# Weights loaded and placed inside the attention stage, and attention's calls in another order

## The edit

The tiles and semaphores for the weights of the factorisation and the MLP move into `FactorWeights` and `MlpWeights`, made ahead of the three blocks, so that they live through all. Their loads are issued by SP in attention's setup, behind the ones rows. VectorE's placing and splitting become `place_factor_weights` and `split_mlp_weights`, called by `late` between attention's steps 32 and 33, on VectorE alone. The setups of `nnmf` and `token_mlp` lose these parts. Their arithmetic is the same. `wraw`, `whi` and `wlo`, which lay in the tiles `nl` and `nh`, get tiles of their own. All lists of attention's calls, except SP's, are written anew. The diff, cut: in the four pairs of lists the order of engines is GpSimd, ScalarE, VectorE, TensorE.

```diff
+def split_mlp_weights(e, mw):
+    e.memset(mw.mean_w[:, :, :], 0.0).then_inc(mw.prepared, 1)
+    e.memset(mw.pick[:, :, :], 0.0).then_inc(mw.prepared, 1)
+    e.memset(mw.eps_c[:, :], 1e-5).then_inc(mw.prepared, 1)
+    e.wait_ge(mw.prepared, 3)
+    for u in range(UNITS):
+        e.memset(mw.mean_w[:, u, 32 * u:32 * u + 32], 1.0 / CH)
+        e.memset(mw.pick[32 * u:32 * u + 1, u, :], 1.0).then_inc(mw.prepared, 1)
+    e.wait_ge(mw.loaded, 16 * 8)
+    e.tensor_scalar(mw.w1g[:, :], mw.w1r[:, :], mw.g2c[:, :], None, ALU.mult).then_inc(mw.prepared, 1)
+    e.wait_ge(mw.prepared, 8)
+    e.tensor_copy(mw.w1[0][:, :], mw.w1g[:, :]).then_inc(mw.prepared, 1)
+    e.tensor_copy(mw.w2[0][:, :, :], mw.w2r[:, :, :]).then_inc(mw.prepared, 1)
+    e.wait_ge(mw.prepared, 10)
+    e.tensor_tensor(mw.w1[1][:, :], mw.w1g[:, :], mw.w1[0][:, :], ALU.subtract).then_inc(mw.prepared, 1)
+    e.tensor_tensor(mw.w2[1][:, :, :], mw.w2r[:, :, :], mw.w2[0][:, :, :], ALU.subtract).then_inc(mw.prepared, 1)
+    e.wait_ge(mw.prepared, 12)
...
+def load_factor_weights(e, fw, Wc):
+    e.wait_ge(fw.zeroed, 1)
+    for g in range(GROUPS):
+        e.dma_start(fw.wraw[0:16, g, :, 0:3, :], Wc[16 * g:16 * g + 16]).then_inc(fw.w_loaded, 16)
+    e.wait_ge(fw.w_loaded, 16 * GROUPS)
+    rows = lambda p, y: fw.wraw[p:p + 16, :, :, y:y + 3, :].rearrange("p g c s x -> p (g c) (s x)")
+    for x in range(PX):
+        for y in range(PY):
+            if (x, y) != (0, 0):
+                e.dma_start(rows(32 * x + 16 * y, y), rows(0, 0)).then_inc(fw.w_loaded, 16)
+
+
+def place_factor_weights(e, fw):
+    e.memset(fw.w1[:, :, :, :, :, :].bitcast(F32), 0.0)
+    e.wait_ge(fw.w_loaded, 16 * (GROUPS + PX * PY - 1))
...
+    e.wait_ge(fw.w_placed, 48)
...
 def nnmf(nc, fw, x_dram, h_dram):
-            sp.wait_ge(zeroed, 1)
-            for g in range(GROUPS):
-                sp.dma_start(wraw[0:16, g, :, 0:3, :], Wc[16 * g:16 * g + 16]).then_inc(w_loaded, 16)
...
-            dve.memset(wraw[:, :, :, :, :], 0.0).then_inc(zeroed, 1)
-            dve.memset(w1[:, :, :, :, :, :].bitcast(F32), 0.0)
...
-            pe.wait_ge(w_placed, 48)
             pe.wait_ge(id_done, 1)
...
-        def images(e, step):
+        def images(e, step, late=None):
...
+                if n == NIMG and late:
+                    late(e)
...
+            load_factor_weights(e, fw, Wc)
+            load_mlp_weights(e, mw, *mlp_in)
             images(e, step)
...
-                i0, i1, i2, i3 = (image(n, p, t, 0), image(n, p, t, 1), image(n, p, t, 2), image(n, p, t, 3),)
-                hidden_low(i3, 3); x1_low(i2, 0); hidden_low(i3, 4); x1_low(i2, 1); hidden_low(i3, 5); e_low(i1, 0)
-                e_low(i1, 1); hidden_low(i2, 0); hidden_low(i2, 1); e_low(i1, 2); hidden_low(i2, 2); e_low(i1, 3); a_low(i1, 0)
-                a_low(i1, 1); a_low(i1, 2); x_low(i0); a_low(i1, 3)
+                i0, i1, i2, i3, = image(n, p, t, 0), image(n, p, t, 1), image(n, p, t, 2), image(n, p, t, 3)
+                hidden_low(i3, 2); a_low(i2, 2); a_low(i2, 3); x1_low(i2, 0); x1_low(i2, 1); hidden_low(i3, 3); hidden_low(i3, 4)
+                e_low(i1, 0); hidden_low(i3, 5); e_low(i1, 1); hidden_low(i2, 0); e_low(i1, 2); a_low(i1, 0); e_low(i1, 3); a_low(i1, 1)
+                x_low(i0); hidden_low(i2, 1)
...
-                i0, i1, i2 = (image(n, p, t, 0), image(n, p, t, 1), image(n, p, t, 2),)
-                x_high(i0); a_high(i1, 3); square(i2, 0); relu(i2, 4); x1_high(i1, 0); x1_high(i1, 1); log_var(i2, 0)
-                inv_root(i2, 0); relu(i2, 5); spread(i0, 0); k_exp(i0); spread(i0, 1); q_exp(i0, 0); relu(i1, 0); e_high(i0, 0)
-                q_exp(i0, 1); log_x(i2, 0); square(i2, 1); e_high(i0, 1); inv_x(i2, 0); relu(i1, 1); log_e(i0, 0); inv_e(i0, 0)
-                q_exp(i0, 2); e_high(i0, 2); log_e(i0, 1); inv_e(i0, 1); q_exp(i0, 3); e_high(i0, 3); log_var(i2, 1)
-                inv_root(i2, 1); relu(i1, 2); log_e(i0, 2); inv_e(i0, 2); a_high(i0, 0); a_high(i0, 1); log_x(i2, 1)
-                relu(i1, 3); inv_x(i2, 1); log_e(i0, 3); inv_e(i0, 3); a_high(i0, 2)
+                i0, i1, i2, i3, = image(n, p, t, 0), image(n, p, t, 1), image(n, p, t, 2), image(n, p, t, 3)
+                log_x(i3, 0); x_high(i0); q_exp(i1, 3); e_high(i1, 3); a_high(i1, 0); a_high(i1, 1); relu(i2, 1); inv_x(i3, 0)
+                log_e(i1, 2); inv_e(i1, 2); relu(i2, 2); square(i3, 1); log_var(i3, 1); inv_root(i3, 1); log_e(i1, 3); a_high(i1, 2)
+                inv_e(i1, 3); x1_high(i1, 0); a_high(i1, 3); x1_high(i1, 1); relu(i2, 3); relu(i2, 4); k_exp(i0); spread(i0, 0)
+                log_x(i3, 1); square(i2, 0); spread(i0, 1); log_var(i2, 0); inv_x(i3, 1); relu(i2, 5); inv_root(i2, 0); q_exp(i0, 0)
+                e_high(i0, 0); q_exp(i0, 1); e_high(i0, 1); log_e(i0, 0); q_exp(i0, 2); inv_e(i0, 0); relu(i1, 0); log_e(i0, 1)
+                e_high(i0, 2); inv_e(i0, 1)
...
+            e.memset(fw.wraw[:, :, :, :, :], 0.0).then_inc(fw.zeroed, 1)
...
-                i0, i1, i2, i3 = (image(n, p, t, 0), image(n, p, t, 1), image(n, p, t, 2), image(n, p, t, 3),)
-                refine_e(i1, 2); scale(i3, 1); affine(i3, 1); floor(i3, 1); x2_make(i2, 0); attended(i1, 2); hidden_high(i2, 3)
-                divide(i3, 0); sum_clamp(i3, 1); back_e(i1, 3); refine_e(i1, 3); attended(i1, 3); back_x(i3, 1); x1_make(i1, 0)
-                x1_make(i1, 1); hidden_high(i2, 4); var_a(i2, 0); var_b(i2, 0); k_max(i0); refine_root(i2, 0); q_max(i0, 0)
-                hidden_high(i2, 5); k_negate(i0); k_copy(i0); refine_x(i3, 1); scale(i2, 0); affine(i2, 0); q_max(i0, 1)
-                floor(i2, 0); k_place(i0); divide(i3, 1); k_inv(i0); context_scale(i0); block_diag(i0); x2_make(i2, 1)
-                sum_clamp(i2, 0); back_x(i2, 0); refine_x(i2, 0); back_e(i0, 0); hidden_high(i1, 0); refine_e(i0, 0)
-                hidden_high(i1, 1); attended(i0, 0); back_e(i0, 1); refine_e(i0, 1); hidden_high(i1, 2); attended(i0, 1)
-                var_a(i2, 1); var_b(i2, 1); refine_root(i2, 1); back_e(i0, 2)
-            images(e, step)
+                i0, i1, i2, i3, = image(n, p, t, 0), image(n, p, t, 1), image(n, p, t, 2), image(n, p, t, 3)
+                affine(i3, 1); x1_make(i1, 1); k_max(i0); floor(i3, 1); k_negate(i0); hidden_high(i2, 3); q_max(i0, 0); k_copy(i0)
+                divide(i3, 0); hidden_high(i2, 4); sum_clamp(i3, 1); q_max(i0, 1); k_place(i0); k_inv(i0); back_x(i3, 1); var_a(i2, 0)
+                refine_x(i3, 1); var_b(i2, 0); context_scale(i0); refine_root(i2, 0); block_diag(i0); divide(i3, 1); hidden_high(i2, 5)
+                scale(i2, 0); back_e(i0, 0); refine_e(i0, 0); affine(i2, 0); attended(i0, 0); floor(i2, 0); hidden_high(i1, 0)
+                back_e(i0, 1); x2_make(i2, 1); refine_e(i0, 1); attended(i0, 1); sum_clamp(i2, 0); hidden_high(i1, 1); back_e(i0, 2)
+                x1_make(i0, 0); refine_e(i0, 2); hidden_high(i1, 2); attended(i0, 2); back_e(i0, 3); var_a(i2, 1); var_b(i2, 1)
+                back_x(i2, 0); refine_e(i0, 3); attended(i0, 3); refine_root(i2, 1); scale(i2, 1); refine_x(i2, 0); x2_make(i1, 0)
+            def late(e):
+                place_factor_weights(e, fw)
+                split_mlp_weights(e, mw)
+            images(e, step, late)
...
-                i0, i1, i2 = (image(n, p, t, 0), image(n, p, t, 1), image(n, p, t, 2),)
-                project(i1, 0); conv(i2, 4, 2); centring(i2, 0); conv(i2, 5, 0); project(i1, 1); variance(i2, 0); conv(i2, 5, 1)
-                keys(i0); conv(i2, 5, 2); q_rows(i0, 0); conv(i1, 0, 0); q_rows(i0, 1); conv(i1, 0, 1); mlp_out(i2, 1)
-                k_turn(i0); conv(i1, 0, 2); x_sum(i2, 0); q_cols(i0, 0); conv(i1, 1, 0); context(i0); q_cols(i0, 1)
-                conv(i1, 1, 1); q_cols(i0, 2); centring(i2, 1); conv(i1, 1, 2); e_sum(i0, 0); conv(i1, 2, 0); q_cols(i0, 3)
-                variance(i2, 1); conv(i1, 2, 1); e_sum(i0, 1); conv(i1, 2, 2); mix(i0, 0); conv(i1, 3, 0); mix(i0, 1)
-                conv(i1, 3, 1); e_sum(i0, 2); conv(i1, 3, 2); mix(i0, 2); conv(i1, 4, 0); mlp_out(i1, 0); e_sum(i0, 3)
-                conv(i1, 4, 1); x_sum(i2, 1); mix(i0, 3)
+                i0, i1, i2, i3, = image(n, p, t, 0), image(n, p, t, 1), image(n, p, t, 2), image(n, p, t, 3)
+                variance(i3, 0); conv(i2, 0, 1); q_cols(i1, 0); q_cols(i1, 1); context(i1); q_cols(i1, 2); conv(i2, 0, 2); conv(i2, 1, 0)
+                q_cols(i1, 3); e_sum(i1, 0); conv(i2, 1, 1); conv(i2, 1, 2); e_sum(i1, 1); mix(i1, 0); mlp_out(i3, 1); mix(i1, 1)
+                x_sum(i3, 0); conv(i2, 2, 0); conv(i2, 2, 1); e_sum(i1, 2); conv(i2, 2, 2); centring(i3, 1); project(i1, 0); e_sum(i1, 3)
+                variance(i3, 1); mix(i1, 2); conv(i2, 3, 0); mix(i1, 3); conv(i2, 3, 1); conv(i2, 3, 2); conv(i2, 4, 0); mlp_out(i2, 0)
+                conv(i2, 4, 1); project(i1, 1); keys(i0); conv(i2, 4, 2); q_rows(i0, 0); conv(i2, 5, 0); conv(i2, 5, 1); x_sum(i3, 1)
```

(10 more changed lines are left out.)

146 lines of the change are left out of this document (70 added, 76 removed).

## The program it belongs to

```python
# layer 1: attention over pixels, then an inverted bottleneck
kv = conv1x1_bn(x, wkv); queries = conv1x1_bn(x, wq)          # 32 and 8 x 32 channels
context = softmax(kv, over pixels) @ kv.T                      # 32 x 32
attended = context applied to softmax(queries, over channels)
x1 = x + conv1x1_bn(relu(attended), wp)
x2 = x1 + conv1x1_bn(relu(depthwise3x3(conv1x1_bn(x1, w1)) + bdw), w2)
# layer 2: layer norm, 25 steps of a factorisation with 3x3 grouped weights, then an MLP
xn = layernorm(x2, over channels) * g1 + b1, floored, divided by its channel sum
wp = abs(Wc) / sum(abs(Wc)); h = 1 / 96
for _ in range(25):
    h = h * conv(xn / conv_t(h, wp), wp); h = h / sum(h, over channels)
y = x2 + h; out = y + gelu(layernorm(y) @ w_fc1 + b_fc1) @ w_fc2 + b_fc2
```

## Baseline

| | us |
|---|---|
| median of three runs | 6629.83 (6629.45 to 6636.96) |
| the profiled execution | 6629.98 |
| its span, first to last instruction | 6628.2 |
| TensorE busy in the span | 6047.8 (91%) |
| VectorE | 5389.0 (81%) |
| GpSimd | 4722.3 (71%) |
| ScalarE | 3777.9 (57%) |

### Its profile

One profiled execution on the slowest core, in us unless ns is written; L12 is line 12 of the kernel. 1 busy time (PEld: TensorE's weight loads), 2 busy tenths in 40 slices (PEclk: granted clock), 3 DMA queues, 4 the chain that ended last, 5 costly groups with the idle time before them and its releaser, 6 DMA issues. The chain is left out here.

```text
span 6628.2 us, 228356 instructions
## 1 busy us (share of the span) xinstructions
PE 6047.8 (91%) x96947; PEld 3495.7 (53%) x96947; DVE 5389.0 (81%) x7881; ACT 3777.9 (57%) x5658; POOL 4722.3 (71%) x3268
## 2 busy tenths in 40 slices
PE   7999999999869999999999998999999999998799
PEld 3444444444345555555556555655655666565343
DVE  5777777766578888888888888888888888888677
ACT  3444444444336666655666665666665666665676
POOL 2434443333248888888888887888888888888577
PEclk9999999999989999999999999999999999999899
DMA  1111111111110000010000001000001000000322
GB/s 30 42 48 41 47 46 49 43 47 43 38 27 3 3 3 3 3 45 3 3 3 3 3 14 34 3 3 3 3 3 45 3 3 3 3 3 12 93 86 62
DMA packets 115658, 157.65 MB, mean 24 GB/s; under 512 B 30512, under 2 KB 79952, under 8 KB 114768
## 3 DMA queue, kind: packets, MB, share of 16 engines
q1 hardware_dynamic: 114768, 144.38, 7.6%
HBM read 53.67 MB, written 52.79 MB: 16 GB/s over the span
## 5 line engine op out<-in xcount | busy, mean ns | idle before, releaser
L240 ACT ACTIVATE nn_yy<-nn_P 128x612 f32<-128x612 f32 x1200 | 817.0, 681 | 1655.4 <-DVE nn_P L329 1636.8
L396 PE MATMUL nn_P<-nn_hh,nn_w 64*64 64x256 f16 x38400 | 1534.5, 273 | 220.5 <-DVE nn_nl L340 107.2
L208 POOL TENSOR_TENSOR nn_hf<-nn_hf,nn_sr 128x512 f32<-128x512 f32 (+1 forms) x800 | 1439.5, 1820 | 154.9 <-DVE nn_sr L362 154.9
L219 POOL TENSOR_TENSOR nn_hl<-nn_hf,nn_hh 128x512 f16<-128x512 f32 (+1 forms) x768 | 1266.6, 1649 | 313.2 <-ACT nn_hh L252 304.1
L396 PEld LDWEIGHTS nn_P<-nn_hh,nn_w 64*64 64x64 f16 x38400 | 1023.2, 106 | 835.1 <-issue 665.3
L403 PE MATMUL nn_P<-nn_nh,nn_w 64*64 64x512 f16 x19200 | 1317.1, 379 | 78.3 <-DVE nn_nl L340 9.2
L329 DVE SCALAR_TENSOR_TENSOR nn_P<-nn_P,nn_xs 128x612 f32<-128x612 f32 x1200 | 960.8, 801 | 233.1 <-PE nn_P L396 208.3
L335 DVE TENSOR_TENSOR nn_P<-nn_P,nn_nh 128x612 f32<-128x612 f32 x1200 | 960.4, 800 | 212.8 <-ACT nn_nh L245 206.1
L396 PE MATMUL nn_P<-nn_hl,nn_w 64*64 64x256 f16 x19200 | 993.3, 270 | 2.5 <-issue 2.4
L340 DVE SCALAR_TENSOR_TENSOR nn_nl<-nn_P,nn_nh 128x612 f16<-128x612 f32 x1200 | 952.5, 794 | 34.3
L245 ACT ACTIVATE nn_nh<-nn_yy 128x612 f16<-128x612 f32 x1200 | 856.1, 713 | 37.9
(11 more groups left out here) (221 smaller groups left out, 7739.9 us busy)
## 6 DMA issues: line engine op xcount, KB each, us to landing
xn_scratch<-at_xb SPq DMA_DIRECT2D x128, 114.8 KB
nn_xs<-xn_scratch SPq DMA_DIRECT2D x48, 306.0 KB, 3.1
at_x<-in_x SPq DMA_DIRECT2D x32, 384.0 KB, 3.7
x_scratch<-at_x SPq DMA_DIRECT2D x64, 192.0 KB, 2.1
h_scratch<-nn_hf SPq DMA_DIRECT2D x48, 256.0 KB, 3.1
ml_xt<-x_scratch SPq DMA_DIRECT2D x32, 384.0 KB, 4.2
ml_ht<-h_scratch SPq DMA_DIRECT2D x128, 96.0 KB
out<-ml_ot SPq DMA_DIRECT2D x64, 192.0 KB, 3.1
```

The costliest lines, as they stand in the source:

```text
L208: e.tensor_tensor(hf[c][:, g, :], hf[c][:, g, :], sr[c][:, :].unsqueeze(1).broadcast_to((128, g.stop - g.start, A_COLS)), ALU.mult).then_i ...
L219: e.tensor_tensor(hl[c][:, g, :], hf[c][:, g, :], hh[c][:, g, :], ALU.subtract).then_inc(h_lo[n], 1)
L240: e.activation(half(yy[k % RING][:, :]), Pv[k % 2], ACT.Ln).then_inc(logged, 1)
L396: return pe.matmul(out[:, 0:AC, rows_y] if near else out[:, 1:BC, rows_y], w1[rows, wp, a, 1 if near else 0, k, cols], (hh, hl)[dp][u][row ...
```

## Expected

Attention goes at TensorE's pace, with a 52.5 us gap ahead of the factorisation's loop. 6629.98 - 69 (pace) - 44.2 (factorisation setup) - 3.8 (MLP setup) + 34.9 (tail) = 6547.9 us; range 6510 to 6605.

## On the chip

Faster: a run takes 1.2% less time than it did.

| | before | after |
|---|---|---|
| median of four runs, us | 6629.64 | 6548.04 (6546.19 to 6551.87) |
| ratio | 1 | 0.9875, 95% interval 0.9863 to 0.9888 |
| profiled execution, us | 6629.98, span 6628.2 | 6551.87, span 6550.1 |

The forecast was 6547.9 us, the median is 6548.04. Behind this agreement stand two large errors in opposite directions: the pace was 13.0 us better than forecast, and the fill, for which the forecast has no term, 15.0 worse. I follow the span's 78.1 us from stage to stage. Columns are those of the rows of before.

The account below looks back on a forecast made before the run.

Parts of the forecast that it names:

- the pace: Attention's steady state: 51.7 us an image instead of 53.98, over 30 intervals, -69 us (-104 to 0).
- the three named waits: TensorE in attention, for packed copies, GpSimd's low halves and VectorE's sum clamp: all go, -2.6 us an image.
- the 0.9 of small steps: Attention: 0.9 us an image that TensorE loses in small steps all over, counted as staying.
- the 0.3 given back for tight places: Attention: 0.3 us an image allowed for q_exp(0), sum_clamp and a_low(3), each with under 0.5 us to spare.
- the slower rival: Rival (c): ScalarE's queue at q_exp(0) makes TensorE lose a wait each image, 55.5 us an image, 6662 us; chance 0.07.
- Loads at attention's start: Factorisation and MLP weight loads on SP behind the ones rows, free at 52.1 us, next work at 78.8: no cost.
- Setups: Weights out of the factorisation's setup, -44.2 us, and out of the MLP's setup, -3.8 us.
- Tail: Attention's end: `late` behind step 32 stops TensorE for 22 us; next block's start +34.9 us (+30 to +40).
- M: End of mlp_out(31, 0), the last image's first mlp; block start forecast at M + 78.4, against 43.5 behind it before.
- rival (d): Attention's tail: the placing is hidden after all, as if floor(30, 1) came before it; 22 us less, 6526; chance 0.06.
- no wait is left: Rival (a): TensorE's step in attention has no wait left, 50.5 us an image, 6513 us; chance 0.12.
- the waits only move: Rival (b): tight places take what the three gave, 52.6 to 53.98 us an image, 6575 to 6617; chance 0.15.

Follow-up runs that it names:

- The order alone: The kernel before with only the five new call lists, weights loaded, split and placed where they were: 6575.14 us, ratio 0.9903.
- the weights alone: The changed kernel with the call lists of before, so only the weights' loading and placing moved: 6618.50 us, ratio 0.9967.
- the version that has it in idle times: The changed kernel with placing and splitting cut into single instructions, laid where VectorE idled in the traces: 6518.32 us, ratio 0.9834.
- the version with the early convolution: The changed kernel with the next image's first convolution part moved right behind part (5, 0) on TensorE: one run, 6626.68 us.

## Review

### Why the prediction came out right, and where it was off

**Pace.** The mechanism was right: the three named waits go, 51.34 us an image against a forecast of 51.7. TensorE's own work by my count is 50.5; of what remains, 0.84, I had foreseen the 0.9 of small steps, and the 0.3 given back for tight places did not come. The place that I feared most, `q_exp`, waits 5.7 us in 24 images instead of 116.7 in 49 waits:

```profile
ACT at_e L895 <- PE at_PB L1251: 5.7, 24, 0.2
```

So the slower rival found nothing to stand on. Of the three places, the convolution's and centring's were tested by moving the call; projection's, for `a_low`, was not, and is read from the groups alone. The slack that the forecast worked out, 7.2 us needed and 10.0 given, is borne out from the other side: given 4.8, TensorE waited 2.0, for a need of some 7. Over 31 images, 0.36 us an image and one interval more make -82.0 instead of -69.

**Fill.** The step that failed is one that the sum does not have. I took the interval "between the mlp of image 0 and that of image 31" and left what lies ahead of it as it was. It cost +15.0 us, nearly the 13.0 that the pace gave beyond its forecast. The order alone shows it as fully (129.8 us); of the 15.0 the projection's place accounts for 2 to 4.5, by two runs; the rest is open. The timelines point at the places of `context` and the fourth query group, at the second image's interleaving, and at matmuls at the lower clock (0.74 for 0.91 of the full clock in 55 to 95 us); no run shows how much each is worth.

**Loads at attention's start.** Nothing, as said: SP's last weight load starts at 51.8 us and its next work, at 78.8 before, comes at 88.3 by the order (88.7 with the order alone, 79.2 with the weights alone). With the weights alone the first mlp comes at 115.6 against 115.0.

**Setups.** -43.6 for -44.2, and -3.8 for -3.8, `xs` in time.

**Tail.** +33.6 for +34.9, and the pause 22.8 us, ended by `floor(30,1)`, for 22. But the prediction gave all of it to the placing, and that is wrong by the runs: 8.8 us are the order's (order alone), and the placing's are 24.9 on top of that order (77.0 less 52.1), or 26.3 against the version that has it in idle times. So the placing pays a little over half of the setups' 47.4 us back, not nearly three quarters. The sum itself (M + 1 + 26.6 + 40 + 10.8) counts all 26.6 us of VectorE's work, and rightly so. The 5 us that I called covered, as TensorE had four convolution parts left, went only into the length of the pause, where they hold, and into the price of rival (d), where they do not: they hide TensorE's idleness, not the price. From M on the end hangs on VectorE's chain of two layer norms, with TensorE waiting 7.84 and 6.46 us in it even without the placing. What is covered is 0 to 2 us.

**The clock.** The forecast let the tail behind the placing be 42 us at the slow clock or 37 at the fast, and took 40; it was 37.9 (1739.60 to 1777.54), at a mean granted clock of 0.63 in 1740 to 1778. The Trainium skill (TensorE: Matmul & The Clock Gate, Part 1: The HAM clock gate) has an idle array fall to the lower of two speeds. The trace agrees on the fall: the sum behind the pause lasts 2.02 us for 1.02. But the pause is not needed for it, as the order alone shows the last mlp at 4.07 us for 2.10 behind a wait of 7.84; a pause of 35.7 us made the rest no longer; and with the weights alone the tail grew by 26.6 us for 26.5 of VectorE's work. As an argument against this place of the placing the fall had no measurable price.

**Rivals.** That no wait is left (50.5 us an image) and that the waits only move (52.6 and over) are excluded by 51.34. That the placing is hidden after all is wrong for this kernel, by the pause of 22.8 us, but the size I gave it, 22 us less, 6526, is what the version in idle times shows on the changed kernel: 27 less, as the whole chain is spared and not the pause alone.

The right total is largely luck. The terms for the setups and the tail held within 1.3 us each, but the pace was 13.0 better, the missing fill 15.0 worse, and the factorisation's loop drifted by 2.7: together the span shrank by 78.1 us instead of 82.1.

### What to carry to other kernels

An order tuned for the steady state is paid for in the fill and the tail, where nothing stands beside each call: lay out the first image and what follows the last one as terms of their own (here +15.0 and +8.8 us against -82.0). Work moved into a thin tail costs its full length even if the busiest engine still has matmuls queued; ask which chain sets the end. Cut in pieces and laid ahead of calls where the trace shows its engine idle, the same 26.5 us cost nothing, while spread evenly they cost 15.

### What was unexpected of the hardware

The factorisation's loop, the same code in all these kernels, took 4246.4 to 4261.8 us from one profile to the next, with a mean granted clock of 0.986 to 0.991 over the span. That is more than most effects at attention's ends; they show at landmarks of the trace, not in totals. TensorE's lower clock also turned up inside the busy steady state, where TensorE works for over nine tenths of the time: behind waits of 1.9 us for the packed copies in two images of the weights alone, and behind waits of 2.0 to 2.5 us in five images of the version with the early convolution. Each such image took some 2 us longer. Most images with like waits kept the high clock.
